# A two-layer decoder's last mixture of experts: the down products of a tile one by one between the next tile's input products

**Profile.** How to read it: one execution, slowest core, us unless ns; L and a number is a source line. 1 busy time by engine, 2 the same in 40 slices (tenths; PEclk the granted TensorE clock), 3 DMA queues, 4 the chain that set the end, 5 groups by cost and what they waited for, 6 DMA issues and landing times. The chain is left out here.

```text
span 2594.2 us, 37475 instructions
## 1 busy us (share of the span) xinstructions
PE 2304.3 (89%) x13054; PEld 858.1 (33%) x13054; DVE 1987.8 (77%) x2868; ACT 1618.2 (62%) x2006; POOL 301.8 (12%) x334
## 2 busy tenths in 40 slices
PE   6888867999999979899887589999999999996897
PEld 3555511222222213344333223333333333332343
DVE  5677789999998125444698689999999999966876
ACT  5555477777777874443422678888888888753211
POOL 5666600000000000000055100000000000000000
PEclk8899956999999998999889679999999999998999
DMA  4454470221100119976111111112112111111100
GB/s 137 135 163 144 142 129 19 67 67 41 28 25 25 31 35 219 217 192 175 38 65 56 56 57 50 31 49 69 32 33 84 33 32 32 33 37 65 54 1 8
DMA packets 196241, 188.49 MB, mean 73 GB/s; under 512 B 18948, under 2 KB 155945, under 8 KB 195645
## 3 DMA queue, kind: packets, MB, share of 16 engines
q1 hardware_dynamic: 195780, 186.03, 26.3%
q10 hardware_dynamic: 288, 0.20, 0.0%
HBM read 144.60 MB, written 41.48 MB: 72 GB/s over the span
## 5 line engine op out<-in xcount | busy, mean ns | idle before, releaser
L2512 ACT ACTIVATE y_probs<-y_E,y_mask_bias 128x1024 f32<-128x1024 f32 x408 | 450.2, 1111 | 143.9 <-PE y_E L2607 142.2
L2824 DVE TENSOR_TENSOR y_acc<-y_acc,y_probs 128x1024 f32<-128x1024 f32 x400 | 487.2, 1218 | 41.3 <-ACT y_probs L2512 24.5
L1221 ACT ACTIVATE x_probs<-x_E 128x1024 f32<-128x1024 f32 x408 | 395.2, 1022 | 127.4 <-PE x_E L1282 126.7
L1406 DVE TENSOR_REDUCE x_maxima<-x_M 128x1 f32<-128x496 f32 x660 | 401.2, 670 | 21.0 <-PE x_M L1262 14.9
L2615 PE MATMUL y_O<-y_probs,y_values 128*64 128x512 f32 x1632 | 395.4, 604 | 0.0
L2603 PE MATMUL y_E<-y_q_parts,y_keys 64*128 64x512 f16 x2448 | 333.4, 378 | 1.5 <-ACT y_copied L2487 1.3
L2487 ACT ACTIVATE y_copied<-y_M 128x1024 bf16<-128x1024 f32 (+1 forms) x246 | 243.4, 989 | 30.2 <-PE y_M L2567 30.1
L1296 PE MATMUL x_O<-x_probs,x_values 128*32 128x512 f32 x1632 | 218.2, 607 | 0.4 <-ACT x_probs L1221 0.4
L1929 DVE TENSOR_TENSOR f_hidden<-f_act_out,f_spread 128x512 f32<-128x512 f32 x160 | 110.6, 692 | 130.9 <-ACT f_act_out L1733 80.6
L1282 PE MATMUL x_E<-qs,x_keys 64*128 64x512 bf16 x1376 | 182.3, 377 | 4.9 <-ACT x_probs L1221 2.7
L1733 ACT ACTIVATE f_act_out<-f_b 128x512 f32<-128x512 f32 x160 | 95.4, 597 | 137.4 <-PE f_b L1799 132.8
(11 more groups left out here) (503 smaller groups left out, 2999.9 us busy)
## 6 DMA issues: line engine op xcount, KB each, us to landing
f_spread<-comb_dram SPq DMA_DIRECT2D x160, 256.0 KB, 4.7
y_values<-v_dram SPq DMA_DIRECT2D x208, 128.0 KB, 2.2
v_dram<-a_v_out SPq DMA_DIRECT2D x26, 512.0 KB, 2.6
k_dram<-a_k_parts SPq DMA_DIRECT2D x26, 512.0 KB, 3.3
x_values<-v_dram SPq DMA_DIRECT2D x100, 128.0 KB, 2.2
y_keys<-k_dram SPq DMA_DIRECT2D x36, 256.0 KB, 2.9
ssm_c_rows<-c_dram SPq DMA_DIRECT2D x16, 512.0 KB, 3.6
v_dram<-a_v_out SPq DMA_DIRECT2D x26, 256.0 KB, 2.1
```

Source lines behind the costliest of these rows:

```text
L1221: nc.scalar.activation(probs[:, n % 2, 2 * g:2 * g + 2, :], psE[:, 2 * g:2 * g + 2, :], ACT.Exp).then_inc(exped, 1)
L1406: V.tensor_reduce(maxima[:, 2 * j + h, qt, c:c + 1], psM[(2 * entry + j) % 3][:, 0:CHUNK0], AX.X, ALU.max).then_inc(max_done, 1)
L2512: A(probs[:, i, :], psE[:, 2 * (i % 2):2 * (i % 2) + 2, :].rearrange("p a b -> p (a b)"), ACT.Exp, bias=mask_bias[:, c * TILES_IN_TURN + i ...
L2824: ins = V.tensor_tensor(acc[:, u % 2, :], acc[:, u % 2, :], probs[:, i, :], ALU.add)
```

**Timings so far.**

| | before |
|---|---|
| time, median of 3 (lowest to highest) | 2596.43 us (2587.91 to 2599.7) |
| time of the profiled execution | 2595.96 us |
| its span | 2594.2 us |
| TensorE matmul busy | 2304.3 us, 89% |
| VectorE busy | 1987.8 us, 77% |
| ScalarE busy | 1618.2 us, 62% |
| GpSimd busy | 301.8 us, 12% |
| 2440 to 2460 us (in this stage): TensorE / VectorE / ScalarE busy | 18.06 / 15.21 / 3.15 us of 20.00 |
| granted TensorE clock there | 1.00 |

**Task.**

```python
def _moe_linear(x, router_w, expert_w):
    logits = x @ router_w.T
    vals, idx = jax.lax.top_k(logits, K)              # K = 2
    probs = jax.nn.softmax(vals, axis=-1)
    onehot = jax.nn.one_hot(idx, n_exp, dtype=x.dtype)
    combine = jnp.einsum('tk,tke->te', probs, onehot)
    out = jnp.zeros((x.shape[0], expert_w.shape[1]), x.dtype)
    for e in range(n_exp):                            # 8 experts
        out = out + combine[:, e:e + 1] * (x @ expert_w[e].T)
    return out
g = _moe_linear(xt, router_gate, w_gate)              # 128 -> 512
u = _moe_linear(xt, router_up, w_up)                  # 128 -> 512
inter = jax.nn.silu(g) * u
d = _moe_linear(inter, router_down, w_down)           # 512 -> 128
...
x = x + _L1_ffn_ref(_layernorm(x, axis=-1), ...)
```

**Modification.** TensorE's eight f32 down matmuls of a tile (two groups of four) stood in two blocks of four, ahead of the next tile's input products 8 and 12. After the change each is followed by one input product: the first of the first group, product 8, the second, product 9, and so on to product 15. Waits and signals stay on the first and the last of each group. The order on VectorE and ScalarE stays as it is.

```diff
-                def down(t, g):
-                    e.wait_ge(S["iT"], t + 1)
-                    need(e, S["y_done"], 2 * t + g - 1)
-                    for c in range(IC):
-                        ins = T.matmul(B[6 + g][:], interT[:, c, :], w_down[:, c, 512 * g:512 * g + 512],
-                                       start=(c == 0), stop=(c == IC - 1))
-                    ins.then_inc(S["down_mm"], 1)
+                def down(t, g, c):
+                    if c == 0:
+                        e.wait_ge(S["iT"], t + 1)
+                        need(e, S["y_done"], 2 * t + g - 1)
+                    ins = T.matmul(B[6 + g][:], interT[:, c, :], w_down[:, c, 512 * g:512 * g + 512],
+                                   start=(c == 0), stop=(c == IC - 1))
+                    if c == IC - 1:
+                        ins.then_inc(S["down_mm"], 1)
...
                     products(t + 1, range(5, 8))
                     route(t)
-                    down(t, 0)
-                    products(t + 1, range(8, 12))
-                    down(t, 1)
-                    products(t + 1, range(12, ITEMS))
+                    for g in range(2):
+                        for c in range(IC):
+                            down(t, g, c)
+                            products(t + 1, range(8 + IC * g + c, 9 + IC * g + c))
```

**Predicted.** TensorE was to set the pace in the alternating phase: 2.2, 3.07, 2.12 and 12.2 us make 19.6 us a tile, 1.6 to 1.8 us less; 7 × 1.7 = 12 us saved gives 2584 us (2577 to 2591, 8 times in 10).

**Effect.** About level: a run takes 0.47% less time than it did.

| | before | after |
|---|---|---|
| median of 10 runs (lowest to highest) | 2596.84 us (2587.91 to 2599.7) | 2583.41 us (2576.64 to 2590.07) |
| ratio of the times, 95% interval | | 0.9953 (0.9939 to 0.9968), that is 8 to 16 us |
| span of the profiled execution | 2594.2 us | 2583.6 us |
| last stage, from its normalisation (line 67) to the end of the span | 2594.2 - 2393.96 = 200.2 us | 2583.6 - 2394.69 = 188.9 us |
| first to last multiply (seven tiles) | 2574.71 - 2427.96 = 146.75 us | 2564.30 - 2428.69 = 135.61 us |

All of the stage's gain lies between the first and the last multiply: 11.1 us in seven tiles, 1.6 us each. From the last multiply to the end the two take 19.5 and 19.3 us.

The account below looks back on a forecast made before the run.

Parts of the forecast that it names:

- the ring: One tile's cycle through TensorE and VectorE, product 15 to the next tile's product 15, forecast at 19.6 us.
- The period as a sum of four stretches: One tile, from the end of product 15: to multiply, product 6, first down product, then alternation; 19.6 us, each term high.
- From the end of product 15 to the multiply: First stretch of the tile: three VectorE mixes up to the multiply, 2.2 us.
- From the multiply to product 6: Second stretch of the tile, taken as in the kernel before: 3.07 us.
- From there to the first down product: Third stretch of the tile, from product 6 to the first down product: 2.12 us.
- The alternating phase: Fourth stretch: eight pairs of one down and one input product on TensorE, 8 × 1.53 = 12.2 us.
- VectorE's work (eight mixes, routing, one combine, 9 to 10 us) fits into the alternating phase: During the eight pairs VectorE's own work fits in 12.2 us, so TensorE sets the pace; product 15 is mixed at once.
- The way to a slower end: TensorE's f16/f32 changes each show 0.43 us: 5.1 us a tile, 2620 us; held unlikely, slower by over 0.5% 0.04.
- VectorE's idle times: VectorE runs dry while TensorE does down blocks: 3.26 us for product 8, 1.04 us for product 12.

**Why the prediction was right.**

The forecast was 2584 us (2577 to 2591), from 1.6 to 1.8 us less in each of seven tiles; measured were 2583.41 us and 1.6 us a tile. The main cause: with the down products one by one, the last input products reach VectorE 1.5 us apart instead of behind a block of 3.4 us, so VectorE is no longer behind when a tile's last one, product 15, is made. It used to begin that mix 1.67 us after the product was ready; now it begins it at once, and all that follows in the ring (three mixes, the multiply, the transposes and the next banks) comes that much earlier. The tile went from 21.16 to 19.51 us, 1.65 us less. With only the second group of down products alternated the mix was 0.53 us late, and a tile took 19.96 us. TensorE's waits went from three (2.0 us a tile) to one (0.77 us), each costing about 0.16 us more than its idle time: with the 18.56 us that a tile took in a kernel in which no wait shows (VectorE's second combine moved behind four mixes), 2.0 us and 3 x 0.16 us make 21.0 us, and 0.77 us and 0.16 us make 19.5 us.

The mechanism was right. That the time came within 1 us of the forecast is in part luck: the seven tiles gave 11.1 us where 12 us were forecast, and the medians of the whole runs are 13.4 us apart.

Step by step:

- **The period as a sum of four stretches.** From the end of product 15 to the multiply, forecast 2.2 us: the changed kernel has 2.18 (product 15 ends at 2502.71 plus three matmuls of 0.216 us, 2503.36; the multiply starts at 2505.54). It has other parts than were forecast: 0.2 us until VectorE begins the mix, and 1.99 us for three mixes that start 0.66 us apart, where the forecast had three mixes of up to 0.75 us and nothing ahead of them. From the multiply to product 6, forecast 3.07: 2489.10 - 2486.03 = 3.07. From there to the first down product, forecast 2.12: 2491.22 - 2489.10 = 2.12. The alternating phase, forecast 12.2: 2503.36 - 2491.22 = 12.14. Sum 19.51 us, forecast 19.6. The two stretches in the middle were taken over from the kernel before unchanged, and they were unchanged because the same chain of VectorE's (multiply, combine, mix 2) holds them.
- **VectorE's work (eight mixes, routing, one combine, 9 to 10 us) fits into the alternating phase, and product 15 is mixed at once.** Held: it waited 2.4 us in those 12.1, and began product 15's mix at 2503.55 us, when the product was ready.
- **The way to a slower end was that each change between f16 and f32 shows a pass of 0.43 us, which would give 2620 us.** It does not happen. One down product and one input product repeat every 1.51 us, their sum when alone (0.86 and 0.65 us), and with the products in pairs, which has half of the changes, two of each repeat every 3.01 us. The Trainium skill, "TensorE: Matmul & The Clock Gate", section "Part 2: What happens when you issue a matmul", gives about 216 ns from one matmul of 512 columns to the next at full clock; the trace of the kernel before agrees, with 0.216 us (12 between 2498.76 and 2501.35 us), and a down product, two records of 0.43 us, takes four times that. The same part of this page of the Trainium skill has 131 ns for matmuls that each have a weight load ahead of them; these do, and the trace shows 216.
- **What might have misled it.** The prediction opened with VectorE's idle times, 3.26 us behind the first block and 1.04 us behind the second, without saying which of them matters. They are 4.3 us and the gain was 1.6. With the first group alone alternated, the 3.26 us fell to 0.7 and the time did not move (146.72 us for seven tiles against 146.75), since VectorE then stood 2.76 us before product 12. With the second group alone alternated the seven tiles took 7.9 us less, although the 3.26 us stayed. The sum came out right because it followed the ring of waits from product 15 to product 15 and did not add up idle time. What counts is how much of VectorE's fixed work (routing 2.2 us, combine 1.6 us, mixes) is still undone when product 15 is ready.
- **The bound after the change.** TensorE, but for one wait. Putting VectorE's second combine behind four mixes took 5.8 us more off seven tiles, made TensorE busy without a gap that shows (20.00 of 20.00 us) and the tile 18.56 us. The whole kernel with both took 0.992 of the time before (0.9899 to 0.9942). With VectorE's mixes of seven tiles done for half of their columns, the seven tiles took 10.6 us less under the blocks, and 3.7 us less under the alternation.

The whole-run gain, 13.4 us by the medians with 8 to 16 us by the interval, is a little over the stage's 11.3 us of the two profiles; that difference is inside the interval and has no cause of its own that was shown.

**What to carry to other kernels.**

When one engine feeds another through a few banks and has other long work to do, spread that work between the feeding steps, most of all the part that stands ahead of the last items of a turn: the same alternation at the start of the turn gave nothing, at its end 7.9 of 11.1 us. Price such a change by the period of the ring, from one wait that holds to the same wait a turn later, and not by the idle times of the engine that starves. Then look at the one wait that is left and ask which of the other engine's operations ahead of it nobody needs yet; here moving a combine of 1.5 us gave another 5.8 us.

The Trainium skill, "Perfetto Trace Analysis", section "Optimization Strategy", advises to find the gaps of the most contended engine and what releases them, and to interleave regimes whose bottleneck differs. The traces here agree, with the addition that the gaps to count are those of the engine that ends up as the bound. TensorE's, with 0.16 us more for each, were 2.5 us a tile before and are 0.9 us now, and 1.6 us were gained; VectorE's 4.3 us promised more than there was to gain.

**What was not expected of the hardware.**

- Inside the stage the time repeats closely, ahead of it it does not. From the stage's normalisation to its first multiply the nine profiles with whole mixes took 34.00 to 34.03 us. The normalisation itself started anywhere from 2384.08 us (the kernel with the first group alone alternated) to 2401.61 us (the kernel after with the later combine), although the program up to there is the same. Differences of a stage's order are read better from a stretch inside the stage than from the whole time.
- The granted clock of the last tile goes with a pause of TensorE. In ten profiles TensorE stood 2.72 to 5.50 us ahead of the last tile's transposes, the granted clock was at 0.50 (1.2 GHz) for a part of that tile, and the 16 passes of its down products took 8.72 to 10.07 us. In the one kernel whose pause was 1.63 us, since VectorE did the last multiply ahead of a combine, the clock stayed at 1.00 (2.4 GHz) and they took 7.11 us. The time at the lower clock does not follow from the pause alone: pauses of 2.98 and 2.99 us were followed by 10.07 and 8.72 us. From the last multiply to the end these two took 20.7 and 19.3 us, and the kernel with the short pause 16.4: of its gain at least the 1.4 us between the first two are what one profile can differ from another.
